# A graph network in five gather passes: pad-only sets are left out, and TensorE spreads the last layer's scores

**Trace summary.** How to read it: one execution, slowest core, us unless ns; L and a number is a source line. 1 busy time by engine, 2 the same in 40 slices (tenths; PEclk the granted TensorE clock), 3 DMA queues, 4 the chain that set the end, 5 groups by cost and what they waited for, 6 DMA issues and landing times. The chain is left out here.

```text
span 10320.1 us, 117642 instructions
## 1 busy us (share of the span) xinstructions
PE 4965.7 (48%) x25243; PEld 4601.9 (45%) x25244; DVE 4069.3 (39%) x6469; ACT 1741.1 (17%) x4842; POOL 7511.5 (73%) x7945
## 2 busy tenths in 40 slices
PE   4455466544444665444445553333333144444555
PEld 4444455544444554444444443333333134444444
DVE  4555522322222443222223332222222566666777
ACT  0111111100000110000000121111111034444566
POOL 7777777777777777777777627777777557777776
PEclk7666677766666776666667755566656576666666
DMA  4222222222222222222222225555555242222222
GB/s 95 54 53 54 56 63 63 58 53 53 53 53 54 64 64 54 53 53 53 53 53 54 51 66 131 132 133 132 132 131 132 69 86 54 54 54 54 54 65 63
DMA packets 814680, 736.42 MB, mean 71 GB/s; under 512 B 384100, under 2 KB 661531, under 8 KB 814011
## 3 DMA queue, kind: packets, MB, share of 16 engines
q0 software_dynamic: 254016, 522.34, 20.9%
q1 hardware_dynamic: 480480, 161.83, 6.9%
q10 hardware_dynamic: 79936, 49.08, 1.6%
HBM read 595.62 MB, written 137.01 MB: 71 GB/s over the span
## 5 line engine op out<-in xcount | busy, mean ns | idle before, releaser
L523 PE MATMUL ps<-ring,onehot 128*128 x18880 | 3683.4, 377 | 3826.1 <-SPq L342 2729.9
L523 PEld LDWEIGHTS ps<-ring,onehot 128*128 128x128 f32 x18880 | 3469.0, 285 | 4023.8 <-issue 4023.6
L467 POOL DMA_INDIRECT ring<-z_rows,idx_ring x1568 | 1479.4, 944 | 660.5 <-issue 476.9
L467 POOL DMA_INDIRECT ring<-wh_rows,idx_ring x1568 | 1481.0, 945 | 595.5 <-issue 474.5
L467 POOL DMA_INDIRECT ring<-x_rows,idx_ring x1568 | 1479.4, 943 | 495.5 <-issue 477.3
L467 POOL DMA_INDIRECT ring<-h_rows,idx_ring x1568 | 1479.5, 944 | 493.4 <-issue 477.6
L467 POOL DMA_INDIRECT ring<-in_x,idx_ring x1568 | 1486.0, 948 | 479.1 <-issue 476.0
L1100 DVE SCALAR_TENSOR_TENSOR onehot<-key,first_node,ps 128x1024 f32<-128x1024 f32 x1180 | 1508.4, 1279 | 685.2 <-issue 658.5
L1112 DVE TENSOR_TENSOR acc<-acc,ps 128x129 f32 x1178 | 336.7, 286 | 3212.5 <-PE ps L523 3210.3
L1559 DVE TENSOR_TENSOR_SCAN work<-onehot,work,ps 128x1024 f32<-128x1024 bf16 x195 | 457.7, 2347 | 1454.5 <-PE ps L526 1454.5
L526 PE MATMUL ps<-ident,ring 128*128 128x128 f32 x1568 | 385.8, 427 | 1208.6 <-SPq L342 1208.6
(11 more groups left out here) (180 smaller groups left out, 3208.9 us busy)
## 6 DMA issues: line engine op xcount, KB each, us to landing
max_rows<-ring SPq DMA_DIRECT2D x392, 256.0 KB, 4.0
onehot<-starts_dram SPq DMA_DIRECT2D x196, 256.0 KB, 3.7
ring<-in_x,idx_ring POOLq DMA_INDIRECT x1568
ring<-h_rows,idx_ring POOLq DMA_INDIRECT x1568
ring<-x_rows,idx_ring POOLq DMA_INDIRECT x1568
ring<-z_rows,idx_ring POOLq DMA_INDIRECT x1568
ring<-wh_rows,idx_ring POOLq DMA_INDIRECT x1568
idx_ring<-in_src SPq DMA_DIRECT2D x784, 4.0 KB
```

The lines of the kernel that those rows point to most:

```text
L467: pool.indirect_dma_start(ring[:, r * J + j, 0:cols], None, table[q], bass.IndirectOffsetOnAxis(idx_ring[:, r, j:j + 1], 0)).then_inc(gath ...
L523: return nc.tensor.matmul(o, lhsT, rhs, start=start, stop=stop)
```

**Old kernel.**

| what | value |
|---|---|
| time, median of 3 (lowest to highest) | 10324.57 us (10321.64 to 10325.45) |
| profiled execution: time / span | 10321.93 us / 10320.1 us |
| GpSimd (POOL) busy | 7511.5 us, 73% |
| TensorE matmul (PE) busy | 4965.7 us, 48% |
| VectorE (DVE) busy | 4069.3 us, 39% |
| ScalarE (ACT) busy | 1741.1 us, 17% |
| one gather on GpSimd / one turning matmul of the EDGE pass | 944 ns / 427 ns |
| share of 16 DMA engines, 8310 to 8330 us of the span | 1.11 and 1.00 |

**Reference program.**

```python
x = _layernorm(x + _L0_gnn_ref(x, edge_index, ...))   # two rounds of mean over edges, then products
x = _layernorm(x + _L1_gnn_ref(x, edge_index, ...))   # sum over edges, two products with batch norms
x = _layernorm(x + _L2_gnn_ref(x, ..., edge_index))   # maximum over edges
x = _layernorm(x + _L3_gnn_ref(x, edge_index, W, a))  # attention: weighted sum over edges
...
# L3: row = src, col = dst
Wh = h @ W
score = Wh[row] @ a_src + Wh[col] @ a_dst
edge_e = jnp.exp(-jax.nn.leaky_relu(score, negative_slope=ALPHA))
e_rowsum = jax.ops.segment_sum(edge_e, row, num_segments=n)
h_prime = jax.ops.segment_sum(edge_e[:, None] * Wh[col], row, num_segments=n)
h_prime = h_prime / e_rowsum[:, None]
```

**Patch.** The last chunk holds 320 edges and 704 pads. Its edges are now placed set by set, so that they fill sets 0, 1 and 2 (sets 0 to 3 in the EDGE pass, which uses the old order within half chunks), and the gathers of the other sets are not issued. SyncE waits for the smaller count. In the GAT pass `p` is loaded into one partition instead of being broadcast to 128, and TensorE lays it over the partitions by a product with a row of ones, once per step; ScalarE's copies are gone. The last chunk's sorted words come in by a second DMA with one word per element.

```diff
@@ -35,6 +35,9 @@
 HALVES = 2
 Q = J // HALVES
 LAPS = CHUNKS // RING
+IN_LAST = N_EDGES - (CHUNKS - 1) * CHUNK
+LAST_SETS = -(-IN_LAST // P)
+LAST_HALVES = -(-IN_LAST // (CHUNK // HALVES))
 ROW = D + 2
 G = 2
 GROUPS = BLOCKS // G
@@ -279,9 +282,19 @@
             {n: sem(f"{w}_{n}") for n in ("sage1", "sage2", "gin1", "gin2", "gin3", "edge", "gat")}
             for w in ("fed", "turned", "copied", "mixed", "used", "stored"))
 
-        idx_src = {q: by_chunk(A["src"]) for q in (SAGE1, SAGE2, GIN)}
+        idx_src = {q: by_chunk(A["src_placed"]) for q in (SAGE1, SAGE2, GIN)}
         idx_src[GAT] = by_chunk(col_dram)
         table = {SAGE1: A["x"], SAGE2: h1_rows, GIN: x1_rows, EDGE: z_rows, GAT: wh_rows}
+
+        def last_sets(q):
+
+            return LAST_HALVES * Q if q == EDGE else LAST_SETS
+
+        def sets_to(q, r, lap):
+
+            less = [J - last_sets(w) if r == RING - 1 else 0 for w in range(q + 1)]
+            last = isinstance(lap, int) and lap == LAPS - 1
+            return J * (q * LAPS + lap + 1) - sum(less[:q]) - (less[q] if last else 0)
 
         def settle(engine):
 
@@ -338,7 +351,7 @@
 
             def announce(q, r, lap):
 
-                sp.wait_ge(gathered[r], 16 * J * (q * LAPS + lap + 1))
+                sp.wait_ge(gathered[r], 16 * sets_to(q, r, lap))
                 sp.sem_inc(S["chunks_here"], 1)
 
             def feed_gathers(q):
@@ -354,7 +367,7 @@
                     stage_idx(q, r, r)
 
             first_idx(SAGE1)
-            dst = A["dst_before"][1:EDGES + 1]
+            dst = A["dst_placed"]
             firsts = dst.rearrange("(c e) -> c e", e=CHUNK)
             with nc.allow_non_contiguous_dma(reason="one word per chunk"):
                 load(samp[:, 0:1], firsts[1:P + 1, 0:1], "samples_loaded")
@@ -432,7 +445,10 @@
             by_place = by_chunk(sorted_dram.rearrange("e o -> (e o)"))
             load(pair_ring[:, :, :], by_place[:, 0:RING, :], "first_words")
             sp.wait_ge(mixed["gat"], GROUPS)
-            load(as_chunks(words), by_place, "words_loaded")
+            load(as_chunks(words)[:, 0:CHUNKS - 1, :], by_place[:, 0:CHUNKS - 1, :], "words_loaded")
+            with nc.allow_non_contiguous_dma(reason="last chunk set by set"):
+                load(as_chunks(words)[:, CHUNKS - 1, :],
+                     sorted_dram[EDGES - CHUNK:EDGES, :].rearrange("(j p) o -> p (j o)", p=P), "words_loaded")
             firsts = sorted_dram.rearrange("(c e) o -> c (e o)", e=CHUNK)
             with nc.allow_non_contiguous_dma(reason="one word per chunk"):
                 load(samp[:, 0:1], firsts[1:P + 1, 0:1], "sorted_samples")
@@ -461,9 +477,9 @@
             pool.iota(iota_i[:, :], [[1, STEPS]], base=0, channel_multiplier=0).then_inc(S["iotas"], 1)
             pool.iota(part_i[:, :], [[1, 1]], base=0, channel_multiplier=1).then_inc(S["iotas"], 1)
 
-            def gather_chunk(q, r):
+            def gather_chunk(q, r, sets=J):
                 cols = ROW if q == GAT else D
-                for j in range(J):
+                for j in range(sets):
                     pool.indirect_dma_start(
                         ring[:, r * J + j, 0:cols], None, table[q],
                         bass.IndirectOffsetOnAxis(idx_ring[:, r, j:j + 1], 0)).then_inc(gathered[r], 16)
@@ -475,20 +491,27 @@
                     gather_chunk(q, r)
                 if q != EDGE:
                     pool.wait_ge(S["src_tabled" if q == GAT else "tabled"], 2)
-                with pool.Fori(1, LAPS) as lap:
+                def refill(r, lap, sets=J):
+
+                    pool.wait_ge(idx_here[r], 16 * (q * LAPS + lap + int(q != GAT)))
+                    if q == EDGE:
+
+                        pool.wait_ge(row_stored[r], 16 * HALVES * lap)
+                    else:
+
+                        side = int(q == GAT)
+                        n = pool.value_load(steps_to[0:1, side, ds((lap - 1) * RING + r, 1)],
+                                            min_val=1, max_val=STEPS)
+                        pool.wait_ge(S["steps_done"], n + WALKS_BEFORE[q] * STEPS)
+                    pool.sem_inc(S["pool_turn"], 1)
+                    gather_chunk(q, r, sets)
+
+                with pool.Fori(1, LAPS - 1) as lap:
                     for r in range(RING):
-                        pool.wait_ge(idx_here[r], 16 * (q * LAPS + lap + int(q != GAT)))
-                        if q == EDGE:
-
-                            pool.wait_ge(row_stored[r], 16 * HALVES * lap)
-                        else:
-
-                            side = int(q == GAT)
-                            n = pool.value_load(steps_to[0:1, side, ds((lap - 1) * RING + r, 1)],
-                                                min_val=1, max_val=STEPS)
-                            pool.wait_ge(S["steps_done"], n + WALKS_BEFORE[q] * STEPS)
-                        pool.sem_inc(S["pool_turn"], 1)
-                        gather_chunk(q, r)
+                        refill(r, lap)
+                for r in range(RING - 1):
+                    refill(r, LAPS - 1)
+                refill(RING - 1, LAPS - 1, last_sets(q))
 
             gathers(SAGE1)
             pool.wait_ge(stored["sage1"], 16 * BLOCKS)
@@ -550,6 +573,27 @@
                                   start=j == 0, stop=j == J - 1)
                     last.then_inc(S["steps_done"], 1)
 
+                def lay_p(k, buf, ready=None):
+
+                    c = pe.value_load(chunk_at[0:1, 1, ds(k, 1)], min_val=0, max_val=CHUNKS - 1)
+                    b = (k - c).with_bounds(min_val=0, max_val=ACC_BLOCKS - 1)
+                    if ready is not None:
+                        pe.wait_ge(S["scores_ready"], ready)
+                    mm(ps[:, P_BANK + buf, 0:P], ones[0:1, :], Y[0:1, ds(b * P, P)]).then_inc(S["p_laid"], 1)
+
+                if q == GAT:
+                    for k in range(3):
+                        lay_p(k, k)
+                    lay_p(3, 0, ready=1)
+                    step(0, 0)
+                    with pe.Fori(0, (STEPS - 4) // 3) as i:
+                        for n in (1, 2, 3):
+                            lay_p(3 * i + (n + 3), n % 3, ready=3 * i + (n + 1))
+                            step(3 * i + n, n % 3)
+                    for k in range(STEPS - 3, STEPS):
+                        step(k, k % 3)
+                    return
+
                 step(0, 0)
                 written = WRITTEN_FROM[q] if between else STEPS
                 if written > 1:
@@ -727,6 +771,8 @@
             pe.wait_ge(S["src_tabled"], 1)
             path_sum(S["src_tables_mm"])
             pe.wait_ge(S["src_tabled"], 2)
+            pe.wait_ge(S["p_loaded"], 16)
+            pe.wait_ge(S["y_padded"], 1)
             walk(GAT)
 
 
@@ -962,7 +1008,7 @@
             act.dma_start(p_dram.rearrange("(b p) -> b p", p=P), lot_a.rearrange("p b f -> p (b f)")[0:BLOCKS, 0:P]
                           ).then_inc(S["p_out"], 16)
             act.wait_ge(S["p_out"], 16)
-            act.dma_start(Y[:, 0:NODES], p_dram.partition_broadcast(P)).then_inc(S["p_loaded"], 16)
+            act.dma_start(Y[0:1, 0:NODES], p_dram.rearrange("(o n) -> o n", o=1)).then_inc(S["p_loaded"], 16)
 
 
             def weigh(k, n):
@@ -973,24 +1019,11 @@
                     last = nc.scalar.mul(at, at, score[:, n % 3, j:j + 1])
                 last.then_inc(S["weights_ready"], 1)
 
-            def lay_p(k, n):
-
-                c = act.value_load(chunk_at[0:1, 1, ds(k, 1)], min_val=0, max_val=CHUNKS - 1)
-                b = (k - c).with_bounds(min_val=0, max_val=ACC_BLOCKS - 1)
-                nc.scalar.copy(ps[:, P_BANK + n % 3, 0:P], Y[:, ds(b * P, P)]).then_inc(S["p_laid"], 1)
-
-            act.wait_ge(S["src_tabled"], 2)
-            act.wait_ge(S["p_loaded"], 16)
-            act.wait_ge(S["y_padded"], 1)
-            for k in range(2):
-                lay_p(k, k)
             weigh(0, 0)
-            lay_p(2, 2)
             with act.Fori(0, GAT_LOOP) as i:
                 chain.enter(i, 6)
                 for n in range(1, 7):
                     weigh(6 * i + n, n)
-                    lay_p(6 * i + (n + 2), n + 2)
                 chain.leave(GAT_LOOP)
 
             def mean_of(b):
@@ -1037,8 +1070,6 @@
 
             for k in range(6 * GAT_LOOP + 1, STEPS):
                 weigh(k, k)
-                if k < STEPS - 2:
-                    lay_p(k + 2, k + 2)
                 last_third(k)
             at = BLOCKS - BATCH
             norm_block(at - 1)
@@ -1616,7 +1647,7 @@
             dve.wait_ge(S["p_turned"], 1)
             v.tensor_copy(lot_a.rearrange("p b f -> p (b f)")[0:BLOCKS, 0:P], ps[0:BLOCKS, SIDE_BANK - 1, 0:P]
                           ).then_inc(S["p_row"], 1)
-            dve.wait_ge(S["words_loaded"], 16)
+            dve.wait_ge(S["words_loaded"], 16 * 2)
             v.tensor_scalar(words_dst, words, (1 << DST_SHIFT) - 1, None, ALU.bitwise_and).then_inc(S["words_ready"], 1)
             dve.wait_ge(S["words_ready"], 1)
```

(6 more changed lines are left out.)

**After the run.** Run time stayed within half a per cent, down by 0.34%.

The changed kernel took 10288.22 us (median of 7 runs, 10285.28 to 10291.68) against 10324.27 us of the kernel before in the same measurement: 36 us less, a ratio of 0.9966 with a 95% interval of 0.9954 to 0.9977. The profiled executions took 10288.58 and 10321.93 us, their spans are 33.3 us apart.

What follows compares the result with a forecast made beforehand. GpSimd's gathers were taken to bound every pass, at 1.25 us each with the gap. Waits 8.6, clock 1.4, EDGE's end 3 and GAT's start 10 summed to 23 us saved, so 10302 us, range 10293 to 10311.

Steps and rivals of the forecast that it cites:

- The start of the last pass: Start of GAT: without the 6.3 MB broadcast the sorted words come 12 us earlier; 10 us net, anywhere from 0 to 20.
- the new load by single words: Start of GAT: the new one-word elements of the sorted words' load take 2 us back from the 12 us.
- The end of the EDGE pass: Last chunk of EDGE comes 5.0 us earlier, but turning matmuls hold TensorE for 6.8 of each 10 us: about 3 us.
- The ends of SAGE1, SAGE2 and GIN: Last chunk comes 6.2 us earlier, so TensorE's waits of 2.70, 2.56 and 3.33 us go, no more: 8.6 us.
- the clock: Two slow products (3.58 and 3.67 us, against 2.05) may run at the higher clock: 0 to 3 us, 1.4 in the sum.
- The end of the last pass: End of GAT: nothing gained, since the last scores follow VectorE's own work, not the fetch.
- The way to a slower kernel: GAT: TensorE's product delays 295 steps by 0.15 us each where VectorE sets the pace, about 10345 us; chance of slower 0.04.

**Why the prediction was wrong.**

The direction was right and the size was not: 10302 us was forecast with a range of 10293 to 10311, and 10288.2 us came. The forecast of 23 us was 13 us from the ends of passes and 10 us from the start of the last pass (GAT); the traces, whose spans differ by 33.3 us, show 17.2 and 16.9 us.

**The main cause of the measured outcome** is two gains of like size. One is the DMA broadcast of the scores, which delayed by 17 us the load of the sorted words, on which the whole last pass waits. Without it the words land after 19.5 us instead of 36.7, and the first refill of the ring waits 5.4 us instead of 22.0. With only the broadcast put back into the changed kernel, the words took 36.5 us, the wait was 23.3 us, and of the gain of 36 us 15.1 us were left; with only the laying by TensorE added to the kernel before, the wait was 5.3 us and the kernel 18.5 us faster than the kernel before beside it. The other is the fetches left out at the ends of the passes: alone they made the kernel 15.1 us faster. Both single gains are known to about 9 us either way; that neither is zero is shown.

**The start of the last pass: 10 us forecast, 16.9 measured.** This is the term that was off the most. The mechanism was right. The step that failed is its size: the forecast let the words come 12 us earlier, an estimate that no row gave, and charged 2 us for the new load by single words. The words came 17.2 us earlier, close to the full 20.3 us that the broadcast had taken to land, and the single words landed at nearly the same time as the rest (19.9 us after issue, the rest 19.5). So most of the broadcast's time is added to the load's, which three sizes of the broadcast show: the full one (6.3 MB, 418 GB/s) landed after 20.8 us and put the words at 36.5 us; half the length to all 128 partitions (3.1 MB, 423 GB/s) landed after 13.0 us and put them at 28.1 us; half the partitions (3.1 MB, 210 GB/s) landed after 22.3 us and put them at 38.2 us. Against the 19.5 us without a broadcast the words are 17.0, 8.6 and 18.7 us late, each time some 4 us less than the broadcast took to land, whatever its bytes. The busy share of the DMA engines does not tell this by itself: it was 0.99 during the full broadcast, and 1.82 and 1.50 while the changed kernel loaded the words beside its gathers, at 70 and 99 GB/s in all (last two columns):

```profile
8293.00:8297.00 4.00, 0.00 (x0) 0.00 (x0) 0.00 (x0) 0.18 (x1) 2.90 (x4) 0.50 1.82 70
8297.00:8301.00 4.00, 0.00 (x0) 0.00 (x0) 0.00 (x0) 0.00 (x0) 2.96 (x4) 0.50 1.50 99
```

The Trainium skill, SBUF — State Buffer, section "Door 1: The DMA port swizzle", says that partitions 0 to 63 reach only 8 of 16 ports, with about 218 GB/s against 436 for all 128; the trace agrees, with 210 and 418. The Trainium skill, DMA: Bandwidth & Descriptors, section "Issuing engines are not separate DMA queues", says that DMAs started by different engines run on the same 16 DMA engines and interleave; the trace agrees, since ScalarE's broadcast delayed SyncE's load by 17 us.

**The end of the EDGE pass: 3 us forecast, 5.6 measured.** The step that failed: 16 turning matmuls of 0.427 us were said to hold TensorE for 6.8 of each 10 us. But each matmul's time overlaps with its neighbours'. The timeline of the changed kernel has eight of them in 1.97 us, where eight times the mean would be 3.4, and the next eight, in 1.92 us, start 1.76 us after the first:

```profile
8034.95 1.97 PE L549 MATMUL ps<-ident,ring 128*128 128x128 f32 x8 [5.66 <-SPq L355]
...
8036.71 1.92 PE L549 MATMUL ps<-ident,work 128*128 128x128 f32 x8
...
8041.15 1.97 PE L549 MATMUL ps<-ident,ring 128*128 128x128 f32 x8 [2.52 <-SPq L355]
```

The last chunk in the kernel before:

```profile
8058.48 1.97 PE L526 MATMUL ps<-ident,ring 128*128 128x128 f32 x8 [8.90 <-SPq L342]
```

So these sixteen hold TensorE for 3.7 us, and it still waits 2.52 us for the last chunk, where it had waited 8.90. The last gather was issued 4.6 us earlier in its pass, nearly the 5.0 us of the four left out. TensorE began on the last chunk 3.8 us behind that gather instead of 5.3, which is 1.4 us more; why it does is open. The last matmuls of the pass gave 0.4 us back: they ran at a granted clock of 0.60, before at 1.00.

**The ends of SAGE1, SAGE2 and GIN: 8.6 us of waits and 1.4 us of clock forecast, 11.3 measured.** The step of the forecast was that a pass gains what TensorE had waited for its last chunk, and not the 6.2 us of the five gathers. It is seen cleanly in GIN, whose product took 2.05 us in both kernels: the wait of 3.33 us went, and the pass gained 3.3. SAGE1 gained 5.3 us: 2.70 of wait, 1.6 as the product on its last chunk went from 3.58 us (granted clock 0.53) to 1.95 (1.00), and 0.7 as the matmuls just ahead ran faster. SAGE2's 2.8 us are close to its wait of 2.56 partly by chance: its product also gave 1.6 us (3.67 to 2.05), but TensorE now waited for VectorE's one-hot matrices instead (0.45 us ahead of the last chunk's first product). Together that is about 4 us of clock and 7.4 of waits, so here the forecast had the clock too small and the waits too large. The clock's part varies: in the trace with the left-out fetches alone, the matmuls ahead of SAGE1's last chunk ran at the low clock (one product took 3.65 us), and the pass gained only 1.3 us.

**The end of the last pass: nothing forecast, nothing measured.** The last four scores follow VectorE's own work, 4.9 to 6.5 us apart, in both kernels. Of the 30 us of gathers left out (24 of 1.25 us) 17.2 came through. The waits behind the first four passes took back 6.6 us in sum (1.1, 3.4 and 3.0 us longer, the fourth 1.1 us shorter), and the end of the last pass the other 6.2.

**The way to a slower kernel** that was named, TensorE's product ahead of each of the 295 steps, cost nothing that can be seen. The products take 190.6 us on TensorE, but from the first refill to the end the last pass took 1948.4 us against 1947.7 before, as the product (0.5 us at the high clock, 0.8 at the low) runs while ScalarE makes weights from the same scores, which takes 2.7 us (as at 9002 us of the span). ScalarE's freed copies brought nothing either: with the broadcast put back, so that TensorE still laid the scores and ScalarE was still free of them, the last pass took 2012.0 us, before 2010.8.

**What to carry to other kernels.**

Ask of a large transfer what it runs beside, and price it by the time that it takes and not by its bytes: here nearly all of that time was added to the transfer beside it, and moving it only picked another victim. If a row of values is needed on every partition but only in small pieces, load it once and spread each piece by a product with ones on an engine that has time. Work left out at the end of a stage is worth about the wait of its consumer for it or its own time, whichever is smaller; and to find how long an engine is held, take the length of a run of instructions from the timeline, not the mean of one times their number.

**What the runs showed of the hardware.**

- A broadcast of 3.1 MB to 64 partitions took as long as one of 6.3 MB to 128: 210 against 418 GB/s, at a busy share of 1.05 and 0.99, 22.3 against 20.3 us to landing. The same 3.1 MB to 128 partitions landed after 13.0 us.
- The load of 1,024 single words, queued behind the 780 KB of the other words, landed only 0.4 us later after issue than they did.
- The busy share of the 16 DMA engines passes 1: 1.50 to 1.82 while the sorted words (780 KB) and the gathers ran at 70 to 99 GB/s in all, without a broadcast beside them. A share near 1 is no sign that they are full.
- A product of sixteen matmuls took 1.95 to 2.05 us at a granted clock of 1.00 (2.4 GHz) and 3.6 to 3.8 us at 0.50 to 0.53 (1.2 GHz, or nearly so). At the end of SAGE1 one such product moved the next stage by 1.6 us.
- The same gathers were busy for 9.4 us more over the five passes in one trace than in another (945 against 944 ns each, 1477.0 against 1474.8 us in SAGE2). No cause was found.
